# Selecting the first layer's queries for four batches together, by eight-largest passes on VectorE

### Which function is being tuned?

```python
# x: (4, 1024, 128); H = 16 heads of 8; top_u = 1024 // 5 = 204
query_norms = norm(Q, axis=2)                      # Q, K, V: (64, 1024, 8)
_, top_idx = top_k(query_norms, top_u)             # ties: the lower token first
Q_sel = take_along_axis(Q, top_idx[:, :, None], axis=1)
attn = softmax(einsum('bud,bld->bul', Q_sel, K) / hd ** 0.5)
out_sel = einsum('bul,bld->bud', attn, V)
out = zeros(...).at[arange(64)[:, None], top_idx].set(out_sel)   # other tokens get 0
x = layernorm(x + out.reshape(4, 1024, 128) @ Wo.T + bo)
# second layer: 8 heads of 16, all 1024 tokens attend, projections of a width that falls by segment
x = layernorm(x + second_attention(x))
```

### What was edited?

The selection of all four batches is made in `first`. VectorE holds 128 rows, two halves of the tokens for each of 64 (batch, head) pairs, 512 norms in each, and runs 26 passes: the eight largest, their places, and their replacement by -1. The two sorted lists of a row are turned and merged by comparing the r-th of one with the (204 - r)-th of the other, which gives one table of token rows for gathers and scatters of all batches. The splitting of k into three bf16 parts is done in `first` as well, by ScalarE and GpSimd, for all batches; v is still projected per batch, in `loop1`. GpSimd's program for `loop1` is unrolled. The stored q and the first attention's output have tokens in order, (B, T, D).

```diff
-SHIFTS = tuple(range(28, 0, -3)) + (0,)
-ROUNDS = len(SHIFTS)
+PASSES = (TOP + 7) // 8
+ROW_Q, ROW_K, ROW_ORDER, ROW_RANKS = 0, 8, 10, 17
...
-PREPARE = ([(1, "q", 0), (1, "q", 1), (2, "squares", 0), (2, "norm", 0), (3, "norm", 1), (3, "upper", 0)]
-           + [(5, "k", 0), (6, "k", 1), (7, "k_cast", 0), (8, "k_rest", 0), (9, "k_cast", 1), (10, "k_rest", 1)]
-           + [(4 + r, "round", r) for r in range(ROUNDS)]
-           + [(15, "positions", 0), (15, "positions", 1), (16, "positions", 2), (16, "positions", 3)]
-           + [(17, "v", 0), (18, "v", 1), (17, "position", 0), (18, "digits", 0), (19, "index", 0), (21, "table", 0)])
-
-PREPARE_FIRST = [({"v": 6}.get(step, slot), step, i) for slot, step, i in PREPARE]
+BANK_STEPS = {"v", "at", "y", "xt", "q2", "k2", "v2", "ft", "fo"}
+
+
+PREPARE = [(17, "v", 0), (18, "v", 1)]
+PREPARE_FIRST = [(0, "v", 0), (0, "v", 1)]
...
+def run(engine, body, unrolled=False):
 
     first, loop1, last1, head2, loop2, last2, end = segments()
     body(first.at(0, None, 0))
-    with engine.Fori(0, B - 1) as i:
-        body(loop1.at(i, i, i + 1))
+    if unrolled:
+        for i in range(B - 1):
+            body(loop1.at(i, i, i + 1))
...
+        n2 = sb("n2", [P, 4, 2, B, H1])
+        left = [sb(f"left{i}", [P, 512]) for i in range(2)]
+        best = sb("best", [P, 2, 8 * PASSES])
...
+            def store_q1(b):
+                sp.wait_ge(a_read, ROW_Q + 2 * b + 2)
+                sp.dma_start(q1_dram[b].rearrange("(a p) d -> p a d", p=P),
+                             q_all[:, b, :].rearrange("p (a d) -> p a d", d=D)).then_inc(q1_out, 16)
...
+                    for b in range(B):
+                        store_q1(b)
+                    store_k1(0)
                     prepared(seg)
                     for u in range(3):
                         load_unit(*seg.unit(u))
-                    turn_ranks(seg)
+                    for b in range(1, B):
+                        store_k1(b)
...
+            def k_rest(b):
+
+                x, part, r = k_from[b % 2], k_parts[b % 2], k_left[b % 2]
+                pool.wait_ge(kc_rdy, b + 1)
+                if b >= 2:
+                    pool.wait_ge(kp_rdy, b - 1)
+                pool.tensor_tensor(r[:, :], x[:, :], part[0][:, :], ALU.subtract).then_inc(kr_rdy, 1)
+                pool.wait_ge(kr_rdy, b + 1)
+                pool.wait_ge(kd_rdy, b + 1)
+                pool.tensor_tensor(part[2][:, :], r[:, :], part[1][:, :], ALU.subtract).then_inc(kp_rdy, 1)
...
-                if v == 0:
-                    pool.wait_ge(q1_out, b * 16 + 16)
-                    pool.wait_ge(y_read, seg.y("table", 0) + 1)
-                pool.sem_inc(p_hold, 1)
+                if seg.layer is None and v == 0:
+                    pool.wait_ge(q1_out, B * 16)
+                    pool.wait_ge(idx_rdy, 1)
                 for i in range(QTS):
-                    h = 2 * v + i // 2
-                    at = bass.IndirectOffsetOnAxis(idx_g[:, i % 2, h:h + 1], 0)
+                    at = bass.IndirectOffsetOnAxis(idx[:, i % 2, b * H1 + 2 * v + i // 2:b * H1 + 2 * v + i // 2 + 1], 0)
                     pool.indirect_dma_start(q_sel[:, v % RING, i, :], None, token_rows(q1_dram), at).then_inc(rows_in[v % RING], 16)
...
-            run(pool, body)
+            run(pool, body, unrolled=True)
...
+            def first_steps(seg):
+
+                for n in range(2 * B):
+                    first_bank(ROW_Q + n, q_all[:, n // 2, n % 2 * 512:n % 2 * 512 + 512])
+                copy_k(0)
+                first_part(0)
+                first_bank(ROW_ORDER, left[0][:, :])
+                copy_k(1)
+                second_part(0)
+                first_part(1)
+                for n in sorted(seg.steps):
+                    slot(seg, n)
+                for b in range(2, B):
+                    copy_k(b)
+                    second_part(b - 1)
+                    first_part(b)
+                second_part(B - 1)
+                first_bank(ROW_RANKS, ranked[:, :, :, :].rearrange("p r c x -> p (r c x)"), HALF)
+                first_bank(ROW_RANKS + 1, ranked_row[:, :, :, :].rearrange("p r c x -> p (r c x)"), HALF)
+                act.wait_ge(w_in, W_DMAS)
+                for u in range(AHEAD):
+                    copy_queries(seg, u)
...
+            def squares(seg, n):
+
+                b, half = n // 2, n % 2
+                q, sq = q_all[:, b, 512 * half:512 * half + 512], cum[:, 512 * half:512 * half + 512]
+                dve.wait_ge(a_read, ROW_Q + n + 1)
+                own(seg, dve.tensor_tensor(sq, q, q, ALU.mult))
+                dve.tensor_reduce(n2[:, :, half, b, :], sq.rearrange("p (t h d) -> p t h d", t=4, d=HD1), AX_X, ALU.add)\
+                   .then_inc(n2_rdy, 1)
+
+            def take_best(seg):
+
+                dve.wait_ge(a_read, ROW_ORDER + 1)
+                for i in range(PASSES):
+                    eight = best[:, 0, 8 * i:8 * i + 8]
+                    now, then = left[i % 2], left[1 - i % 2]
+                    own(seg, dve.max(eight, now[:, :]))
+                    done_after(seg, dve.max_index(best_at[:, 8 * i:8 * i + 8], eight, now[:, :]))
+                    if i + 1 < PASSES:
+                        own(seg, dve.match_replace(then[:, :], eight, now[:, :], -1.0))
+
+            def turned_round(tile_, n):
+
+                whole = tile_[:, 0:n]
+                return bass.AP(whole.tensor, whole.offset + (n - 1), [list(whole.ap[0]), [-1, n]])
+
+            def rank_rows(seg):
+
+                dve.tensor_copy(best[:, 1, 0:TOP], turned_round(best[:, 0], TOP)).then_inc(best_rdy, 1)
+                dve.wait_ge(v_step, seg.it * STEPS[seg.name] + (done[0] + done[1]))
+                for i, at in enumerate((best_at[:, 0:TOP], turned_round(best_at, TOP))):
+                    dve.tensor_scalar(best_row[:, i, :], at, float(H1), first_row[:, 0:1], ALU.mult, ALU.add)\
+                       .then_inc(rowno_rdy, 1)
+
+            def merge(seg):
+
+                n = B * H1
+                dve.wait_ge(a_read, ROW_RANKS + 1)
+                own(seg, dve.tensor_tensor(is_first[:, :, :], ranked[:, 0, :, 0:n], ranked[:, 1, :, n:2 * n], ALU.is_ge))
+                dve.wait_ge(a_read, ROW_RANKS + 2)
+                low, high = ranked_row[:, 0, :, 0:n], ranked_row[:, 1, :, n:2 * n]
+                own(seg, dve.tensor_tensor(row_f[:, :, :], low, high, ALU.subtract))
+                own(seg, dve.tensor_tensor(row_f[:, :, :], row_f[:, :, :], is_first[:, :, :], ALU.mult))
+                dve.tensor_tensor(idx[:, :, :], high, row_f[:, :, :], ALU.add).then_inc(idx_rdy, 1)
...
-                for n in sorted(seg.steps):
-                    slot(seg, n)
+                for n in range(2 * B):
+                    squares(seg, n)
+                take_best(seg)
+                rank_rows(seg)
+                merge(seg)
...
+            def turn_norms():
+
+                bank = first_bank(ROW_ORDER)
+                pe.wait_ge(n2_rdy, 2 * B)
+                for t in range(4):
+                    ins = pe.transpose(tile(bank, t), n2[:, t].rearrange("p a b h -> p (a b h)"), ident[:, :])
+                ins.then_inc(a_mm, 1)
+
+            def turn_ranks(n, src, ready, count):
+
+                bank = first_bank(ROW_RANKS + n)
+                pe.wait_ge(ready, count)
+                for i in range(2):
+                    for c in range(2):
+                        ins = pe.transpose(tile(bank, 2 * i + c)[0:HALF, :], src[:, i, HALF * c:HALF * c + HALF], ident[:, :])
+                ins.then_inc(a_mm, 1)
+
+            def first_steps(seg):
+
+                for n in range(2 * B):
+                    first_q(n)
+                for n in range(2):
+                    first_k(n)
+                turn_norms()
+                for n in range(2, 4):
+                    first_k(n)
+                for n in sorted(seg.steps):
+                    slot(seg, n)
+                for n in range(4, 2 * B):
+                    first_k(n)
+                turn_ranks(0, best, best_rdy, 1)
+                turn_ranks(1, best_row, rowno_rdy, 2)
...
```

More of the change, by code:

```diff
@@ L210, in segments @@
     return out
-def run(engine, body):
+def run(engine, body, unrolled=False):
     first, loop1, last1, head2, loop2, last2, end = segments()
     body(first.at(0, None, 0))
-    with engine.Fori(0, B - 1) as i:
-        body(loop1.at(i, i, i + 1))
+    if unrolled:
+        for i in range(B - 1):
+            body(loop1.at(i, i, i + 1))
+    else:
+        with engine.Fori(0, B - 1) as i:
+            body(loop1.at(i, i, i + 1))
     body(last1.at(0, B - 1, 0))
@@ L349, in build @@
         ybank = ps("ybank", [P, 512])
[L350 removed]
+        xbank_b = xbank[:, :].bitcast(BF16)
+        abank = mbank + sbank
+        k_from, k_left, k_parts = (k32, q32), (rest, norms), (k_part, q_part)
         w1_in = sem("first_weights_loaded")
@@ L367, in build @@
```

(127 more changed lines are left out.)

291 lines of the change are left out of this document (57 added, 234 removed).

### What did one profiled run look like?

One profiled execution on the slowest core, in us unless ns is written; L12 is line 12 of the kernel. 1 busy time (PEld: TensorE's weight loads), 2 busy tenths in 40 slices (PEclk: granted clock), 3 DMA queues, 4 the chain that ended last, 5 costly groups with the idle time before them and its releaser, 6 DMA issues.

```text
span 1284.7 us, 26192 instructions
## 1 busy us (share of the span) xinstructions
PE 901.8 (70%) x8716; PEld 426.5 (33%) x8716; DVE 865.3 (67%) x2095; ACT 537.0 (42%) x1093; POOL 393.2 (31%) x362
## 2 busy tenths in 40 slices
PE   2313563775646756477775889988989888899894
PEld 1111221432213322143332344434444344444342
DVE  4674578554785547855557776877777676688891
ACT  0100231232312323123362556655656466566674
POOL 3006044274441754417576413200140014100000
PEclk9996666676656866567777989999999899899997
DMA  3111002121021110211212311321122301322110
GB/s 115 49 43 34 16 17 80 33 47 32 16 80 32 37 43 16 80 32 41 69 50 100 86 34 51 133 84 51 51 100 84 113 24 51 133 67 69 35 46 23
DMA packets 56758, 73.75 MB, mean 57 GB/s; under 512 B 15409, under 2 KB 30272, under 8 KB 56640
## 3 DMA queue, kind: packets, MB, share of 16 engines
q1 hardware_dynamic: 48448, 71.25, 16.9%
q0 software_dynamic: 8192, 1.03, 1.7%
HBM read 29.81 MB, written 29.25 MB: 46 GB/s over the span
## 4 chain that ended last, share of the span: by engine, by line
PE 42%; DVE 21%; issue 14%; POOL 7%; DMA 6%; ACT 5%; SPq 4%; DVEq 0%; ACTq 0%; POOLq 0%
PE vbank L1398 11%; PE sbank L1386 10%; PE mbank L1368 9%; DVE mx_halves L1112 6%; PE ybank L1310 4%; POOL q_sel L740 3%; POOL attention L757 3%; DMA queries<-g_row 3%; PE xbank L1411 2%; DMA queries<-q_parts 1%; DVE cmp L1001 1%; DVE stats L1152 1%; PE ybank L1446 1%; DMA q_sel<-q_tokens,idx_gather 1%; PE ybank L1306 1%
## 5 line engine op out<-in xcount | busy, mean ns | idle before, releaser
L1112 DVE TENSOR_REDUCE mx_halves<-mbank 128x1 f32<-128x512 f32 (+1 forms) x768 | 492.3, 685 | 175.0 <-PE mbank L1368 159.8
L812 ACT ACTIVATE probs<-sbank 128x512 f32<-128x512 f32 (+1 forms) x768 | 406.1, 566 | 306.4 <-PE sbank L1386 302.9
L1386 PE MATMUL sbank<-queries,keys 128*128 128x512 bf16 (+1 forms) x768 | 276.8, 410 | 45.6 <-ACT probs L812 25.1
L1398 PE MATMUL vbank<-probs,values 128*32 128x128 f32 (+1 forms) x6144 | 288.9, 295 | 3.8 <-ACT pv_sb L824 3.5
L1368 PE MATMUL mbank<-keys,queries 128*128 128x512 bf16 (+1 forms) x768 | 271.4, 435 | 18.3 <-DVE mx_halves L1112 16.0
L757 POOL DMA_INDIRECT attention<-o_sel,idx_scatter x128 | 141.9, 1109 | 267.7 <-DVE o_sel L1148 208.1
L1398 PEld LDWEIGHTS vbank<-probs,values 128*32 128x32 f32 x6144 | 145.4, 115 | 196.5 <-issue 146.1
L740 POOL DMA_INDIRECT q_sel<-q_tokens,idx_gather x128 | 149.0, 1164 | 136.9 <-issue 132.0
L762 POOL TENSOR_TENSOR var<-mv,eps_t 128x8 f32<-128x8 f32 x12 | 2.4, 202 | 431.9 <-DVE mv L1156 431.8
L1331 PE MATMUL xbank<-ident_b,q_slots 102*96 102x102 bf16 x128 | 16.4, 272 | 154.7 <-DVE q_slots L1095 154.7
L1368 PEld LDWEIGHTS mbank<-keys,queries 128*128 128x128 bf16 (+1 forms) x768 | 81.7, 119 | 116.4 <-DVE mx_halves L1112 41.6
(11 more groups left out here) (163 smaller groups left out, 795.6 us busy)
## 6 DMA issues: line engine op xcount, KB each, us to landing
k_parts<-k_part SPq DMA_DIRECT2D x48, 256.0 KB
keys<-k_parts SPq DMA_DIRECT2D x64, 192.0 KB, 2.6
values<-v_all SPq DMA_DIRECT2D x32, 256.0 KB, 2.8
q_parts<-q_part SPq DMA_DIRECT2D x24, 256.0 KB
queries<-q_parts SPq DMA_DIRECT2D x32, 192.0 KB, 2.9
values<-v_all SPq DMA_DIRECT2D x32, 128.0 KB, 2.5
xT<-in_xT SPq DMA_DIRECT2D x4, 512.0 KB, 3.8
attention<-x SPq DMA_DIRECT2D x4, 512.0 KB, 3.8
```

The source lines that it names most:

```text
L812: act.activation(probs[:, kt % RING, 0:L.nq], sbank[kt % 2][:, 0:L.nq], ACT.Exp, scale=L.scale).then_inc(exp_done, 1)
L1112: dve.tensor_reduce(to, mbank[(2 * q + c) % M_BANKS][0:L.qw, :], AX_X, ALU.max).then_inc(max_red, 1)
L1386: pe.matmul(sbank[kt % 2][:, 0:L.nq], keys[:, s, kt * P:kt * P + P], queries[:, s, q0:q0 + L.nq], start=True, stop=True).then_inc(score_mm, 1)
L1398: ins = pe.matmul(vbank[VW * g:VW * g + VW, 0:w], values[:, s, c:c + VW], probs[:, kt % RING, g * w:g * w + w], start=(kt == 0), stop=(kt ...
```

### How fast was the old version?

| what | before |
|---|---|
| median of 3 runs | 1281.44 us (1281.43 to 1281.65) |
| profiled execution, its own time | 1286.48 us |
| its span in the trace | 1284.7 us |
| PE busy | 901.8 us (70%) |
| DVE busy | 865.3 us (67%) |
| ACT busy | 537.0 us (42%) |
| POOL busy | 393.2 us (31%) |
| granted TensorE clock, mean | 0.822 |
| chain that ended last | PE 42%, DVE 21%, issue 14%, POOL 7%, DMA 6%, ACT 5%, SPq 4% |

### What happened to the run time?

The edit saved 15.9% of the run time.

| what | before | after |
|---|---|---|
| median | 1281.43 us (1280.19 to 1281.65, 4 runs) | 1078.43 us (1070.94 to 1082.75, 4 runs) |
| ratio, 95% interval | | 0.8411 [0.8357, 0.8466] |
| profiled execution, its own time / span | 1286.48 / 1284.7 us | 1082.75 / 1080.8 us |
| DVE busy | 865.3 us | 753.1 us |
| PE busy | 901.8 us | 835.9 us |

The account below looks back on a forecast made before the run. No engine was taken as full: first-layer units wait behind the chain of selection steps. 1281 us - 195 us over three batches + 5 us for the beginning = 1091 us, range 1066 to 1130 us.

Parts of the forecast that it names:

- The gain comes from the three bodies: First-layer loop bodies: units wait behind the chain of selection steps; removing it saves 65 us each, 195 us over three batches.
- A body would be about 96 us: First-layer loop: 64 score tiles in 85 us, GpSimd floor 90 us a batch; with v steps, start and waits 96 us.
- A loop at the last batch's pace: Bad case for the first-layer loop: it reaches only the last batch's 111 us, giving 1136 us in all.
- Norms at VectorE at 46 us: Beginning: eight q halves at about 2.7 us of TensorE instead of two bring the norms to VectorE at about 46 us.
- 26 passes in 50 us: Beginning, VectorE: 26 passes of three instructions over 512 elements, 0.61 us each plus a short dependency gap, 50 us in all.
- The k splits and stores of the other batches hide under the passes, or nearly: Beginning: the other batches' k splitting and stores run under VectorE's 26 passes, adding nothing or nearly nothing.
- Merge 5 us, first gather near 102 us, 5 us allowed for the whole beginning: Beginning: turning and merging ranks takes about 5 us; first gather near 102 instead of 99.6 us; 5 us allowed overall.
- The slower side: Strongest way to slower: eight-largest instructions at 3.1 instead of 0.64 us, 77 of them add 190 us, 1283 us; slower 0.03.

### Why the time came out as it did

The main cause, shown: the search and most of the other preparation no longer run between the attention units of the three loop bodies. With them a body took 162.0 us, without them 94.2 us; that is 203.4 us of the 203.9 us that the span fell. Nothing was won or lost elsewhere (-0.9 us at the beginning, +0.4 us in the rest). The kernel before was taken apart in steps. With one search round in place of eleven a body took 144.3 us, so that ten rounds are 17.7 us; without the last round, the scans, digits, one-hot work and index products it took 117.5 us, another 26.8 us; without squares and norms too it took 109.1 us, another 8.4 us. The remaining 14.9 us, to 94.2 us, are the q and k projections, the k splitting, the table turned per batch and the rest of the change. The first three terms are single runs with their traces and depend on the order in which the parts were taken out; the last is what is left. Unrolling GpSimd's program alone left a body at 162.1 us and the time at 1282.58 us.

None of this work filled an engine (TensorE was busy 98 and VectorE 102 of 161 us). It cost time because the queues are in order and each waits for the other. TensorE's 67 us between a body before and one after are 22.5 us of work and 44.5 us of idle time. Of the idle time 18.2 us were spent at the steps themselves, waiting for VectorE's counts, squares and one-hot products, while the score tiles behind stood too. A larger part, 23.6 us, was not spent at a step: VectorE had long instructions of the search in its queue and came later to the next unit's gathered queries, for which TensorE waited 38.2 us a body before and 14.6 us after. VectorE's own waits for the gathers were short, 2.7 us a body before and 0.8 us after. The runs bear this out: over three bodies that wait was 118.3 us before, 97.8 us with one round, 55.1 us without the search and 48.6 us after the change.

Step by step, as it was forecast:

- *The gain comes from the three bodies, where units wait behind the chain of selection steps, about 65 us each.* Right, and a little low: 67.8 us each.
- *A body would be about 96 us: units without steps pass at 85 us a batch, and GpSimd's eight indirect DMAs a unit make 90 us.* The size was right (94.2 us), and the queue is as full as was said: a pitch of 1.40 us nearly throughout, 0.30 us of it "issue" that the busy time leaves out. Of such a record the Trainium skill's page "Perfetto Trace Analysis", section "DMA Instruction — SWDGE (GPSIMD)", says that the recorded span ends when the descriptors are generated and not when the data has moved; the trace agrees, 1.10 us recorded against 2.3 to 4.0 us to landing for the gathers of the kernel before. But as what sets the body it was weaker than it sounded. With half the scatters left out, 22.4 us less for GpSimd, a body still took 90.5 us, and with all of them in place bodies took 94.2 us in one execution and 92.3 us in another. So the queue costs a body 2 to 4 us above the next limit, and that the body came out so near 96 us is in part luck. That next limit is probably the turns between TensorE and VectorE in the units (TensorE busy 74 of 91 us, 13.4 us of its waits for the queries that VectorE prepares); what exactly sets the 90.5 us was not tried.
- *A loop at the last batch's pace, 111 us, as the bad case, 1136 us.* It did not come: a body took 94.2 us. The last batch itself, which still carries the steps to the second layer, takes about 111 us as before.
- *Norms at VectorE at 46 us.* Mis-sized: the first pass started at 37.45 us. The start of the work was 2 us earlier. The eight q halves were costed at 2.7 us each, 21.6 us, and took 16.8 us: the first five followed each other at 2.5 us, the last three at 1.4 us, with 1.16 us of TensorE for the same eight matmuls that took 2.08 us at first. The last 2 us are the way from the last half to the first pass, which the forecast had not listed. The granted clock reads 1.00, full speed, for 16 to 29 us and for 29.2 to 36 us alike, so the rows leave open why.
- *26 passes in 50 us, an instruction at half the reduction over 1024 (0.61 us).* Mis-sized the other way: 0.69, 0.68 and 0.68 us, plus 0.09 and 0.07 us for loading the eight values ahead of the place and replace instructions, 2.17 us a pass and 56 us in all. Halving the reduction over 1024 was the slip: the time does not halve with the elements, 1.22 us over 1024 and 0.69 us over 512 in the same traces. With each instruction doubled the first gather moved by 59.2 us, so no part of the passes is hidden.
- *The k splits and stores of the other batches hide under the passes, or nearly.* Right, and fully: GpSimd's last piece of them ended at 65.5 us, 28 us before the passes did.
- *Merge 5 us, first gather near 102 us, 5 us allowed for the whole beginning.* The merge took 5.0 us, from 93.3 to 98.33 us. The two misses above, 8.5 us too much and 6 us too little, nearly cancelled, which is luck: first gather at 98.33 us (99.57 us before), the beginning 0.9 us shorter.
- *The slower side: eight-largest instructions at several cycles an element, 3.1 us each, 1283 us.* They are not: 0.69 us for 512 elements. The sum for this case was also off by 2 us: 1091 + 190 is 1281 us.
The forecast of 1091 us missed 1078.43 us by 13 us: 8 us for the three bodies (203 us saved, not 195) and 6 us for the beginning (0.9 us shorter, not 5 us longer), to within 2 us. Of these 6 us about half is the allowance above the forecast's own first gather, which was to leave only 2.4 us later than before.

A part of the gain passed through the clock, but a small one. Over the three bodies the granted clock rose from 0.67 to 0.81, and TensorE's busy share from 61% to 79%. In the second body, scores, maxima and values took TensorE 28.3 + 27.1 + 29.9 = 85.3 us for 64 tiles before; after, 25.9 + 26.4 + 29.4 = 81.7 us for about 67 tiles, so 78 us for 64. These records overlap each other, so this is an estimate: some 7 of the 68 us.

### What carries over to other kernels?

Preparation that is put between units of work is not free just because the engines have idle time there: here 42 us of VectorE and 22 us of TensorE a body cost 68 us. Look at what the busiest engine waits for, also where no step of the preparation stands: the largest wait here, 38 us a body, was for the units' own queries, which stood behind the search in VectorE's queue. If the same preparation can be done for several batches at once in the partitions (64 rows in two halves instead of one batch's 16 rows in copies), doing it ahead can cost as little as doing one. Before calling a full queue the floor, take a piece of its work away: here the queue was nearly full, and the next limit stood 2 to 4% below it.

### What did the runs show of the hardware?

- MAX8, FIND_INDEX8 and MATCH_REPLACE8 over 128 x 512 f32 take 0.69, 0.68 and 0.68 us, as long as a plain reduction of that size (0.69 us). GpSimd's subtractions of 128 x 1024 f32 (2.13 us each, eight of them) ran beside the passes without slowing them: 694 to 697 ns for every MAX8 with the passes doubled, a mean of 695 ns in the kernel after.
- A small cast on VectorE did suffer beside GpSimd. In the beginning of the kernel after, a 128 x 128 cast took 5.25 us (0.23 us before) while GpSimd cleared v for 3.51 and 1.80 us:

```profile
3.34 3.51 POOL L667 MEMSET v_all<- 128x4096 f32 x1
3.42 5.25 DVE L955 CAST ident_b<-ident 128x128 bf16<-128x128 f32 x1 [1.32 <-POOL ident L666]
```

  The Trainium skill's "GPSIMD Engine Reference", Key points, says that GpSimd shares its SBUF interfaces with VectorE, and that VectorE instructions in a two-port mode or with two inputs contend. The cast fits that, and the untouched MAX8 passes (one input) too. So does the last batch of the kernel after, where small VectorE instructions on a unit's queries met GpSimd's operations on 128 x 1024: a cast took 2.15 us (0.22 us elsewhere) and a subtraction with two inputs 2.36 us (0.20 us elsewhere), while a small reduction kept its 0.16 us:

```profile
477.05 0.16 DVE L1063 TENSOR_REDUCE mx<-mx_halves 102x4 f32<-102x8 f32 x1
...
479.30 2.15 DVE L1044 CAST q_slots<-q_sel 102x96 bf16<-102x96 f32 x1
481.44 2.34 POOL L682 TENSOR_TENSOR q_part<-rest,ones_t 128x1024 bf16<-128x1024 f32 x1
481.48 2.36 DVE L1045 TENSOR_TENSOR q_rest<-q_sel,q_slots 102x32 f32<-102x32 f32 x1
```

  In the beginning the memsets behind the slow cast on VectorE began at 9.54 us (6.75 us before), and the biases and the first q stand behind those, so the cast probably cost the beginning some 2.8 us; this was not tried. A memset of VectorE did not suffer: 1.76 us beside GpSimd's clearing of v in the kernel before, 1.76 us with GpSimd idle in the kernel after.
- Run-to-run spread differs: 1070.94 to 1082.75 us over four runs after, 1280.19 to 1281.65 us over the four of before beside them, but 1276.06 to 1284.88 us over 13 later ones of before. Its source was not looked for.
- A gap on TensorE at the loop's turn, 4.9 and 5.7 us at the two turns, showed in one kernel of eight, the kernel before without its search, with no release in the trace. It stays open.
